# A state recurrence in a graph network kernel: GpSimd makes the step inputs of five of sixteen states

**Profile.** The page is one execution under the profiler, slowest core; times in us unless marked ns, Lnnn a source line. Parts: engine busy times, 40 slices in busy tenths (PEclk is TensorE's granted clock), DMA queues, the critical chain, the costliest instruction groups (busy, mean ns, idle before and its releaser), DMA issues.

```text
span 668.9 us, 10697 instructions
## 1 busy us (share of the span) xinstructions
PE 483.6 (72%) x3640; PEld 376.4 (56%) x3645; DVE 440.3 (66%) x867; ACT 224.8 (34%) x334; POOL 170.3 (25%) x126
## 2 busy tenths in 40 slices
PE   1678888984999677776656684983975677757792
PEld 1578865584999577675546443551433344436561
DVE  6675883326544758772873598099966999969605
ACT  5445343102343100000863221149562555411310
POOL 0000001000000478877487000000330566630000
PEclk9978899995999969997597667697786699979986
DMA  5000010004588233333238600000000000000001
GB/s 172 3 1 0 1 64 1 1 12 146 182 278 250 95 77 84 83 85 87 71 78 173 241 9 0 0 1 0 0 0 1 0 0 1 0 0 1 0 1 38
DMA packets 18405, 37.45 MB, mean 56 GB/s; under 512 B 8856, under 2 KB 10900, under 8 KB 17604
## 3 DMA queue, kind: packets, MB, share of 16 engines
q1 hardware_dynamic: 8126, 26.58, 12.5%
q0 software_dynamic: 10240, 10.33, 6.7%
HBM read 24.37 MB, written 12.44 MB: 55 GB/s over the span
## 4 chain that ended last, share of the span: by engine, by line
PE 42%; DVE 20%; POOL 12%; issue 11%; ACT 10%; DMA 4%; ACTq 0%; SPq 0%; DVEq 0%; POOLq 0%
POOL A L419 12%; PE PS L874 8%; PE PS L707 7%; PE PS L777 7%; PE PS L717 6%; PE PS L818 5%; DVE A L1523 3%; DMA A<-table,idx 3%; PE PS L915 2%; DVE st L1119 2%; ACT A L567 2%; PE PS L698 1%; DVE A L1528 1%; PE PS L966 1%; DVE A L1461 1%
## 5 line engine op out<-in xcount | busy, mean ns | idle before, releaser
L419 POOL DMA_INDIRECT A<-table,idx x80 | 108.1, 1351 | 140.6 <-issue 128.8
L777 PE MATMUL PS<-A 125*125 (+1 forms) x1520 | 116.1, 243 | 33.2 <-issue 20.3
L777 PEld LDWEIGHTS PS<-A 125*125 125x125 f16 x1520 | 112.0, 156 | 37.2 <-issue 37.2
L1357 DVE TENSOR_SCALAR A<-iota,edgef,A 125x626 f16<-125x626 f16 x160 | 63.1, 469 | 20.0 <-PE PS L764 19.1
L707 PE MATMUL PS<-A 128*125 128x256 f16 (+1 forms) x330 | 56.5, 331 | 16.2 <-DVE A L1534 6.0
L707 PEld LDWEIGHTS PS<-A 128*125 128x125 f16 (+1 forms) x330 | 48.0, 166 | 22.6 <-issue 6.9
L874 PE MATMUL PS<-A 128*125 128x256 f16 x480 | 54.7, 278 | 2.1 <-DVE A L1312 2.1
L874 PEld LDWEIGHTS PS<-A 128*125 128x125 f16 x480 | 54.5, 139 | 2.2 <-issue 2.2
L435 POOL TENSOR_TENSOR A<-A 128x625 f32<-128x625 f32 x32 | 41.6, 1304 | 48.0 <-PE PS L1031 23.7
L717 PE MATMUL PS<-A 128*128 128x512 f32 (+5 forms) x140 | 40.8, 452 | 15.6 <-ACT A L623 9.2
L915 PE MATMUL PS<-A 125*125 125x256 f16 x200 | 33.7, 335 | 19.3 <-ACT A L567 13.8
(11 more groups left out here) (254 smaller groups left out, 751.0 us busy)
## 6 DMA issues: line engine op xcount, KB each, us to landing
table<-A SPq DMA_DIRECT2D x16, 560.0 KB
A<-in_w SPq DMA_DIRECT2D x16, 256.0 KB, 4.2
A<-in_w SPq DMA_DIRECT2D x1, 2560.0 KB, 8.8
A<-in_w SPq DMA_DIRECT2D x1, 1536.0 KB, 8.2
counts<-A SPq DMA_DIRECT2D x1, 1367.2 KB
A<-counts SPq DMA_DIRECT2D x1, 1367.2 KB
A<-table,idx POOLq DMA_INDIRECT x80, 4.0
A<-in_rows SPq DMA_DIRECT2D x1, 1280.0 KB, 11.5
```

Of the source, the lines that this page charges most:

```text
L419: pool.indirect_dma_start(gath_of(t // GR, t % GR), None, table.rearrange("r n f -> (r n) f"), bass.IndirectOffsetOnAxis(idx[:, t:t + 1], ...
L777: mm(PS[0:T, at_:at_ + T], src_[:, s * T:s * T + T], onehot, start=False, stop=False, skip_group_check=True)
L1357: last = dve.tensor_scalar(wohs[j][:, k], iota[0:T, :], edgef[:, 0, ds(t, 1)], wsplit[:, k, ds(t, 1)], ALU.is_equal, ALU.mult)
```

**Old kernel.**

- median of 3 runs: 668.73 us (668.1 to 673.86)
- profiled execution, its own time: 670.68 us
- its span: 668.9 us
- mean granted TensorE clock: 0.857 of full
- VectorE busy: 440.3 us (66%)
- GpSimd busy: 170.3 us (25%)
- TensorE busy: 483.6 us (72%)
- scans, line 1523: 32 x 1435 ns, 517.9 to 583.0 us of the span
- GpSimd products, line 435: 32 x 1304 ns
- VectorE multiplications, line 1516: 32 x 802 ns (median)

**Reference program.**

```python
xc  = silu(conv(xc) + conv_b)
dbc = xc @ x_proj_w.T                                   # 16 + 16 + 16 columns
dt  = softplus(dbc[:, :16] @ dt_proj_w.T + dt_proj_b)
Bm, Cm = dbc[:, 16:32], dbc[:, 32:48]
A   = -exp(A_log)
dA  = exp(dt[:, :, None] * A)
dBx = (dt * xc)[:, :, None] * Bm[:, None, :]            # the step inputs
h_t = dA_t * h_(t-1) + dBx_t                            # over the 625 nodes
y_t = h_t @ C_t
```

**Modification.** For the states 3, 6, 9, 12 and 15 GpSimd makes the step inputs, in SBUF (`dBxS`). For that TensorE spreads the B row of such a state two states ahead, ScalarE copies it to SBUF (`Bs`), and GpSimd multiplies it by `dtx` one state ahead, between its products. The scans of these states read `dBxS` in SBUF instead of `dBxP` in PSUM. The other eleven states are made as before.

```diff
--- before.py
+++ after.py
@@ -25,6 +25,7 @@
 Q = 128
 NH, FH = 4, 64
 NS = 16
+POOL_STEPS = (3, 6, 9, 12, 15)
 RK = 16
 DB = RK + 2 * NS
 K4 = 4
@@ -270,6 +271,8 @@
         Cs = cut(a0(19375, 1250), 2)
         hc = cut(a0(20625, 1250), 2)
         hss = [hs, cut(a0(9450, 1250), C)]
+        Bs = a0(13125, N)
+        dBxS = cut(a0(21875, 1250), C)
         dA = a0(0, 2500).rearrange("p (j c n) -> p j c n", j=2, c=C)
         PTt = cut(a0(2500, NT * N, T), NT)
         yn = cut(a0(5625, NT * D, T), NT)
@@ -325,6 +328,10 @@
         def x_rows(ap):
 
             return ap.rearrange("(s p) f -> p s f", p=T)
+
+        def dve_steps(n):
+
+            return n - sum(m < n for m in POOL_STEPS)
 
         block = ctx.enter_context(nc.Block())
 
@@ -425,7 +432,18 @@
                 pool.tensor_tensor(P[:, s], P[:, s], CT[:, s:s + 1].to_broadcast([T, NH, N]), ALU.mult
                                    ).then_inc(S("p_pool"), 1)
 
+            def step_inputs(n):
+
+                j = POOL_STEPS.index(n)
+                pool.wait_ge(S("Bs_ready"), j + 1)
+                if j:
+                    pool.wait_ge(S("scanned"), C * (POOL_STEPS[j - 1] + 1))
+                for c in range(C):
+                    pool.tensor_tensor(dBxS[:, c], dtx[:, c], Bs, ALU.mult).then_inc(S("dBx_pool"), 1)
+
             for n in range(NS):
+                if n + 1 in POOL_STEPS:
+                    step_inputs(n + 1)
                 for c in range(C):
                     k = C * n + c
                     pool.wait_ge(S("scanned"), k + 1)
@@ -651,6 +669,12 @@
             act.wait_ge(S("dt_ready"), 1)
             act.wait_ge(S("A_ready"), 1)
             for n in range(NS):
+                if n + 2 in POOL_STEPS:
+                    j = POOL_STEPS.index(n + 2)
+                    act.wait_ge(S("B_early"), j + 1)
+                    if j:
+                        act.wait_ge(S("dBx_pool"), C * j)
+                    act.activation(Bs, row_ps, ACT.Copy).then_inc(S("Bs_ready"), 1)
                 for c in range(C):
                     k = C * n + c
                     if k >= 2 * C:
@@ -1034,15 +1058,20 @@
 
             def row_of(k, n):
                 wide(3 * BANK, 128, [(pick[:, k * NS + n:k * NS + n + 1].to_broadcast([128, 128]), parts)]
-                     ).then_inc(S("C_mm" if k else "B_mm"), 1)
+                     ).then_inc(S("C_mm" if k else "B_early" if n in POOL_STEPS else "B_mm"), 1)
 
             for n in range(NS):
                 if n:
                     pe.wait_ge(S("C_ready"), n)
-                row_of(0, n)
+                if n + 2 in POOL_STEPS:
+                    row_of(0, n + 2)
+                    pe.wait_ge(S("Bs_ready"), POOL_STEPS.index(n + 2) + 1)
+                if n not in POOL_STEPS:
+                    row_of(0, n)
                 if n >= 2:
                     add_states(n - 2, 0)
-                pe.wait_ge(S("B_used"), C * (n + 1))
+                if n not in POOL_STEPS:
+                    pe.wait_ge(S("B_used"), C * (dve_steps(n) + 1))
                 row_of(1, n)
                 if n >= 2:
                     add_states(n - 2, 1)
@@ -1509,19 +1538,24 @@
             dve.wait_ge(S("dt_ready"), 1)
 
             for n in range(NS):
-                dve.wait_ge(S("B_mm"), n + 1)
-                for c in range(C):
+                of_pool = n in POOL_STEPS
+                if not of_pool:
+                    dve.wait_ge(S("B_mm"), dve_steps(n) + 1)
+                for c in range(0 if of_pool else C):
                     if n:
                         dve.wait_ge(S("scanned"), C * (n - 1) + c + 1)
                     dve.tensor_tensor(dBxP[:, c], dtx[:, c], row_ps, ALU.mult).then_inc(S("B_used"), 1)
                 for c in range(C):
                     k = C * n + c
-                    dve.wait_ge(S("B_used"), k + 1)
+                    if of_pool:
+                        dve.wait_ge(S("dBx_pool"), C * POOL_STEPS.index(n) + c + 1)
+                    else:
+                        dve.wait_ge(S("B_used"), C * dve_steps(n) + c + 1)
                     dve.wait_ge(S("dA_ready"), k + 1)
                     if n >= 2:
                         dve.wait_ge(S("hc_ready"), k - 2 * C + 1)
-                    dve.tensor_tensor_scan(hss[n % 2][:, c], dA[:, n % 2, c], dBxP[:, c], 0.0,
-                                           ALU.mult, ALU.add).then_inc(S("scanned"), 1)
+                    dve.tensor_tensor_scan(hss[n % 2][:, c], dA[:, n % 2, c], dBxS[:, c] if of_pool else dBxP[:, c],
+                                           0.0, ALU.mult, ALU.add).then_inc(S("scanned"), 1)
             dve.wait_ge(S("scanned"), C * NS)
             dve.wait_ge(S("rankB_ready"), 1)
             for s in range(NT):
```

**Outcome.** The edit cost 2.1% of the run time.

| | before | after |
|---|---|---|
| median | 671.41 us (6 runs, 668.1 to 676.64) | 685.59 us (6 runs, 684.61 to 688.55) |
| ratio, 95% interval | | 1.0213 (1.0178 to 1.0249) |
| span of the profiled execution | 668.9 us | 686.7 us |
| first scan to the end of the last | 517.89 to 583.02: 65.1 us | 522.17 to 603.68: 81.5 us |
| end of the last scan to the addition behind the attention part | 19.4 us | 16.4 us |

The kernel became slower by 2.1%. Medians are taken over all runs of a kernel, but ratios and their intervals over its fast runs alone, which leaves out runs over 1.5% above its fastest (three of 31 of the kernel before in the experiments, four of ten of the one with the inputs two states ahead, whose trace is of such a run), so that a ratio can differ from the quotient of the medians.

The account below looks back on a forecast made before the run. GpSimd's work and the ten SBUF scans, excluding each other, were to bound three states at 13.6 us. Cycles (5 us) and start (4.9 us) lose together up to 10 us, overlapping waits may return one or two: 677.5 us, range 672.0 to 681.5.

Parts of the forecast that it names:

- The exclusion: In the recurrence, ten SBUF scans of about 1.42 us and GpSimd's work exclude each other: three states take at least 13.6 us.
- The start: Up to the scan of state 3: early row, its copy and GpSimd's late first inputs make that scan 4.9 us late.
- The cycle: Three states of the recurrence: 10.76 + 2.84 = 13.6 us at least, 1.2 us more, 5 us from state 3 to 15.
- The tail: The stretch behind the scans: claimed to stay about as it is.
- The strongest rival outcome: Scans don't contend with GpSimd: cycles gain 0.5 to 1.4 us each, start loses about 2.3 us, near 666 us; no separate chance.

**Why the prediction was right in direction and wrong in size.**

The prediction said 677.5 us, with a range from 672.0 to 681.5 us; measured were 685.59 us against 671.41 us before, slower by 2.1% instead of 1.3%.

**Main cause.** Giving ten multiplications to GpSimd spared VectorE 1.41 us in a cycle of three states and put two waits for GpSimd in their place, each larger than that. The ten scans of the five states read two inputs from SBUF and took 2.50 us instead of 1.44 us, 10.7 us by the distance of their starts; with one input put back in PSUM and all else kept the time fell from 685.59 to 673.26 us. And VectorE waited 10.0 us for the step inputs; with the inputs made one state earlier in GpSimd's order the wait vanished and the time fell to 674.31 us. Taking away either one brought the kernel back to about the time before (ratios 1.0023 and 1.0012, intervals from 0.999 to 1.0056 and 0.997 to 1.0054), so by these intervals either one alone leaves a loss of 0.6% at the most, and it takes both for 2.1%. The two don't add up: taking both away gave 672.07 us, as a wait for a row and a longer stretch behind the scans came in their place.

**The exclusion: right, and it was the decisive step.** The prediction read it from one operation of VectorE with two SBUF inputs that took 5.44 us beside a GpSimd operation and 2.76 us alone (what was left of the GpSimd operation, 2.81 us, and its own time make 5.57 us, near the 5.44 us but not just that). The scans showed the same: 2504 ns from SBUF, 1436 ns from PSUM in the same kernel. The Trainium skill, page "SBUF — State Buffer", section "Who interferes with whom", states this rule, that a VectorE instruction with two SBUF inputs contends with a GpSimd instruction that reads SBUF; this trace agrees.

**The start: right in kind, a little too large.** A loss of 4.9 us until the end of state 3 was forecast, from the early row and the late first product; the trace shows 4.0 us.

**The cycle: the step that failed.** The prediction added GpSimd's operations and the exclusive scans to 13.6 us for three states, called that the least, and used it as the length: 1.2 us more than before, 5 us in all. Measured were 15.1 to 16.0 us, 15.5 us in the mean, 3.1 us more than 12.37 us and 12.4 us in all. What it put at nothing was the wait for the step inputs, 1.9 us in each cycle. A bound by busy time is the length only if the engine never waits, and GpSimd was busy for 12.7 us of these 15.5 us. The prediction had the evidence before it: GpSimd's 1.44 us of idle time in each state ended with a sum of TensorE. It counted them as free capacity, though they were a wait. The step inputs stood behind a product that waited for such a sum, and they were ready 1.9 us after VectorE had finished its scans. As a size 13.6 us was near: with the inputs one state earlier three states took 13.4 to 13.6 us. There it was VectorE that was busy for all but 0.4 us, so that run doesn't show by itself that GpSimd's work and the scans together set the length.

**The tail: assumed unchanged, but it shrank.** From the last scan to the addition behind the attention part it took 16.4 instead of 19.4 us. VectorE's five comparisons there (before, then after) ran beside fewer of GpSimd's operations:

```profile
583.05 8.97 DVE L1528 TENSOR_SCALAR A<-A,ncol 125x625 f32<-125x625 f32 x5
```

```profile
603.72 5.38 DVE L1562 TENSOR_SCALAR A<-A,ncol 125x625 f32<-125x625 f32 x5
```

The missed 7.4 us of the cycles were partly hidden by this and by the smaller loss at the start: 4.0 + 12.4 - 3.0 = 13.4 us, where the medians differ by 14.2 us. That the measured time lies only 8 us above the forecast is in part the luck of these two.

**The strongest rival outcome** was 666 us, if scans didn't contend with GpSimd. The run whose scans read PSUM is that case, and it took 673.26 us: the wait for inputs, 10.2 us there, used up the gain. Even without either wait the kernel took 672.07 us, as by its trace the early row delayed another row in the shared PSUM region and VectorE waited up to 1.43 us for it in each cycle, about the 1.41 us that it had been spared.

**What stays open.** Why the product ahead of the inputs is late is settled only in part. With TensorE's sums put ahead of the C row the wait fell to 1.07 us in the later cycles but the time stayed at 685.76 us (four runs). And how much of the 15.5 us belongs to TensorE's slower clock (below) was not tried by itself. The wait for the inputs doesn't hang on it: it was 1.88 or 1.89 us in the cycles at 0.78 and at 0.89 alike. But making the inputs one state earlier also brought the clock to 1.00 in all cycles, so what that edit gained may not be the wait alone.

**What to carry to other kernels.**

Before work goes to an engine that looks idle, see what ends its idle time: if that is a wait on another engine, the new work starts behind the wait, and it must be placed where its result is ready when the consumer wants it, as one state earlier here (10.0 us of waiting to none). Watch where the moved result is stored: a second SBUF input turned scans of 1.44 us into 2.50 us beside a busy GpSimd, while with that operand in PSUM they took 1.44 us beside the same work of GpSimd. A bound from busy times is the least a stage can take, and its length only where no engine waits.

**What the runs showed of the hardware.**

The exclusion's price to VectorE differed with the load of GpSimd. The same ten scans from SBUF took 2.50 us (median) where GpSimd was busy for 12.7 of 15.5 us, and 1.74 us where GpSimd only had its own products (busy for 8.7 of 12.7 us); there four of the five pairs took 3.09 to 3.10 us against 2.79 us from PSUM, and GpSimd's two products beside them 3.57 us instead of 2.69 us, so that GpSimd bore most of it.

TensorE's granted clock fell with the waits. Before, in the steady cycles it was 1.00 (2.4 GHz); after, 0.79, 0.89, 0.78 and 0.89 in the four cycles, a mixture of 2.4 and 1.2 GHz, although TensorE was busy for a similar share (11.7 of 15.95 us against 8.6 of 12.37 us, busy times that are themselves longer at the lower clock). Ahead of the drop it had stood for 1.93 us behind a copy and for 1.17 us behind a product. From 540.52 to 548.54 us it had 0.63, and the sums first took nearly twice as long, as the timeline of after shows:

```profile
538.90 0.44 PE L741 MATMUL PS<-A,pick 128*128 128x512 bf16 x2 [1.93 <-ACT A L677]
...
540.52 2.47 PE L1055 MATMUL PS<-A,ident 128*128 128x512 f32 x4 [1.17 <-POOL A L453]
...
543.75 2.41 PE L1055 MATMUL PS<-A,ident 128*128 128x399 f32 x4
...
546.47 1.30 PE L1055 MATMUL PS<-A,ident 128*128 128x512 f32 x4
```

The cycles with the lower clock (0.79 and 0.78) are those in which VectorE also waited 0.8 and 0.6 us for a B row, and they took 0.8 to 0.9 us longer than the other two. With TensorE's sums ahead of the C row the cycle of 17.25 us had 0.70 and the three of 14.25 us had 1.00. Whether the clock made the waits or the waits the clock, these traces don't tell.
